# Ranks behind the picks, and one-hots stored as they are read, in the sort of a graph kernel

**Profile.** One profiled execution on the slowest core, in us unless ns is written; L12 is line 12 of the kernel. 1 busy time (PEld: TensorE's weight loads), 2 busy tenths in 40 slices (PEclk: granted clock), 3 DMA queues, 4 the chain that ended last, 5 costly groups with the idle time before them and its releaser, 6 DMA issues. The chain is left out here.

```text
span 20150.9 us, 69907 instructions
## 1 busy us (share of the span) xinstructions
PE 2485.5 (12%) x17889; PEld 2150.6 (11%) x17889; DVE 8577.0 (43%) x7106; ACT 2766.6 (14%) x1894; POOL 13608.3 (68%) x13469
## 2 busy tenths in 40 slices
PE   1211222222222211111150000000000000000000
PEld 0111222222222200000130000000000000000000
DVE  5666676676776566666621111111113222222223
ACT  0000100100100022222221111111110111111110
POOL 5665566666566566666537777777776777777775
PEclk7555555555555555555575555555555555555555
DMA  3111111111111133333321111111112222222221
GB/s 72 45 41 53 50 50 58 50 50 58 49 50 58 37 104 100 100 100 100 98 66 48 47 47 47 47 47 47 47 46 35 48 48 48 48 48 48 48 48 41
DMA packets 613752, 1142.94 MB, mean 57 GB/s; under 512 B 331103, under 2 KB 383040, under 8 KB 571200
## 3 DMA queue, kind: packets, MB, share of 16 engines
q0 software_dynamic: 430432, 388.76, 10.3%
q10 hardware_dynamic: 34560, 436.30, 5.3%
q1 hardware_dynamic: 148704, 317.25, 4.9%
HBM read 617.82 MB, written 523.59 MB: 57 GB/s over the span
## 5 line engine op out<-in xcount | busy, mean ns | idle before, releaser
L787 POOL DMA_INDIRECT by_src<-H,sort_place_i x3240 | 3141.7, 970 | 1963.2 <-DVE sort_place_i L857 992.2
L403 POOL DMA_INDIRECT rel_G<-rel_table,rel_idx x3240 | 3474.2, 1072 | 1313.8 <-issue 1033.2
L403 POOL DMA_INDIRECT att_G<-att_table,att_idx x3240 | 3419.3, 1055 | 1093.5 <-issue 1093.5
L403 POOL DMA_INDIRECT lead_rows<-h_table,wsum_idx x3120 | 2953.3, 947 | 1608.2 <-issue 938.4
L562 DVE SCALAR_TENSOR_TENSOR rel_Gf<-rel_Sf,rel_keep_first,rel_Gf 128x64 f32<-128x64 f32 x54 | 18.1, 334 | 4000.6 <-ACT rel_Gf L659 2159.7
L538 DVE TENSOR_TENSOR_SCAN att_near<-att_near,er_in 128x60 f32<-128x60 f32 x54 | 19.1, 354 | 3471.8 <-DMA att_G<-att_table,att_idx 3471.8
L934 PE MATMUL pG<-sort_cnt,sort_lowT 128*128 128x98 f32 x6480 | 1295.7, 364 | 893.0 <-DVE sort_prod L843 554.2
L439 DVE TENSOR_TENSOR wsum_low<-iota_b,wsum_parts 128x3840 fp8e4<-128x3840 bf16 x216 | 896.1, 4148 | 1105.0 <-remote 1035.6
L934 PEld LDWEIGHTS pG<-sort_cnt,sort_lowT 128*128 128x128 f32 x6480 | 1177.1, 272 | 901.5 <-DVE sort_prod L843 559.4
L706 PE MATMUL wsum_C<-wsum_high,wsum_low 128*128 128x98 fp8e4 x6480 | 715.7, 266 | 3985.2 <-issue 2858.6
L843 DVE TENSOR_TENSOR sort_prod<-pG,sort_high 128x392 f32<-128x392 f32 x810 | 453.2, 565 | 1495.2 <-remote 873.6
(11 more groups left out here) (389 smaller groups left out, 7818.2 us busy)
## 6 DMA issues: line engine op xcount, KB each, us to landing
scan_att<-att_S ACTq DMA_DIRECT2D x54, 1980.0 KB
scan_wsum<-wsum_S ACTq DMA_DIRECT2D x54, 1920.0 KB
sort_keys<-key_rows SPq DMA_DIRECT2D x54, 1920.0 KB
scan_pool<-pool_S ACTq DMA_DIRECT2D x72, 1440.0 KB
scan_rel<-rel_S ACTq DMA_DIRECT2D x54, 1920.0 KB
pool_row<-by_src SPq DMA_DIRECT2D x36, 1485.0 KB
sort_lows<-low_rows SPq DMA_DIRECT2D x54, 960.0 KB
sort_feat<-in_attr SPq DMA_DIRECT2D x54, 960.0 KB
```

Source lines behind the costliest of these rows:

```text
L403: pool.indirect_dma_start(out=G[s][:, j, :], out_offset=None, in_=table, in_offset=bass.IndirectOffsetOnAxis(ap=idx[s][:, j:j + 1], axis=0 ...
L787: pool.indirect_dma_start(out=by_src, out_offset=bass.IndirectOffsetOnAxis(ap=place_i[s][:, j:j + 1], axis=0), in_=row[s][:, j, :], in_off ...
```

**Old kernel.**

- time, median of 3 runs: 20174.07 us (20148.58 to 20181.76)
- the profiled execution: 20152.62 us, span 20150.9 us
- GpSimd busy in the span: 13608.3 us (68%)
- VectorE busy: 8577.0 us (43%)
- ScalarE busy: 2766.6 us (14%)
- TensorE matmul busy: 2485.5 us (12%)
- loads per column: `sort_keys`, `sort_lows`, `sort_feat`: 1920.0, 960.0, 960.0 KB
- granted TensorE clock, 3000 to 4500 us: 0.58

**Reference program.**

```python
def _L1_gnn_ref(x, edge_index, edge_attr, u, batch, W1, b1, W2, b2):
    row = edge_index[0]                     # src; the edges come ordered by dst
    seg_sum = jax.ops.segment_sum(edge_attr, row, num_segments=N)
    seg_max = jax.ops.segment_max(edge_attr, row, num_segments=N)
    ...
    h = jnp.concatenate([seg_sum, seg_max, seg_mean, u[batch]], axis=1)
    h = jax.nn.relu(h @ W1 + b1)
    return h @ W2 + b2
```

**Change tried.** The transposed one-hot `lowT` changes its layout from [P, 60, 128] to [P, 128, 60]; VectorE now reads `lows` and writes `lowT` in the order of memory, and TensorE takes its weights `lowT[:, :, j]` at a stride of 60 elements. The key comparison no longer overwrites `keys`; it reads them in order and writes, at a stride of 128 elements, into the memory of `lowT` (free after the picks), where the rank's sum then reads in order. The ranks come behind the picks in VectorE's queue. The loads have a semaphore each: that of `lows` starts when the one before has been turned into a one-hot, `feat` follows it, `keys` when the ranks are done.

```diff
-                lowT = sb("sort_lowT", [P, L, P], F32, c)
+                lowT = sb("sort_lowT", [P, P, L], F32, c)
...
+                            sp.wait_ge(ones_ready, k + 1)
+                            sp.sem_inc(loading, 1)
+                            sp.dma_start(lows[:].unsqueeze(1), every_low[:, bass.ds(k, 1), :]).then_inc(lows_loaded, 16)
+                            sp.wait_ge(rows_ready, k + 1)
+                            sp.sem_inc(loading, 1)
+                            sp.dma_start(feat[s][:], attr.rearrange("(p j) f -> p j f", p=P)[:, bass.ds(k * L, L), :]).then_inc(loaded[s], 16)
                             sp.wait_ge(ranked, k + 1)
+                            sp.sem_inc(loading, 1)
                             sp.dma_start(keys[:].unsqueeze(1), earlier_keys[:, bass.ds(k, 1), :]).then_inc(keys_loaded, 16)
-                            sp.dma_start(lows[:].unsqueeze(1), every_low[:, bass.ds(k, 1), :]).then_inc(keys_loaded, 16)
-
-                            sp.wait_ge(rows_ready, k + 1)
-                            sp.dma_start(feat[s][:], attr.rearrange("(p j) f -> p j f", p=P)[:, bass.ds(k * L, L), :]).then_inc(loaded[s], 16)
...
-                        dve.wait_ge(keys_loaded, 32 * k + 32)
-                        v.tensor_tensor(lowT[:], lows[:].rearrange("p (x j) -> p j x", j=L),
-                                        own_near.unsqueeze(2).to_broadcast([P, L, P]), ALU.is_equal).then_inc(ones_ready, 1)
+                        dve.wait_ge(lows_loaded, 16 * k + 16)
+                        v.tensor_tensor(lowT[:], lows[:].rearrange("p (x j) -> p x j", j=L),
+                                        own_near.unsqueeze(2).to_broadcast([P, P, L]), ALU.is_equal).then_inc(ones_ready, 1)

                     def rank_in_tile(k):

+                        dve.wait_ge(keys_loaded, 16 * k + 16)
                         by_row = keys[:].rearrange("p (x j) -> p x j", j=L)
-                        v.tensor_tensor(by_row, by_row, parts[:, 2, :].unsqueeze(1).to_broadcast([P, P, L]), ALU.is_equal).then_inc(matched, 1)
+                        match = lowT[:].rearrange("p x j -> p (x j)")
+                        v.tensor_tensor(match.rearrange("p (j x) -> p x j", j=L), by_row,
+                                        parts[:, 2, :].unsqueeze(1).to_broadcast([P, P, L]), ALU.is_equal).then_inc(matched, 1)
                         dve.wait_ge(matched, k + 1)
-                        v.tensor_reduce(rank[:], keys[:].rearrange("p (x j) -> p j x", j=L), AX, ALU.add).then_inc(ranked, 1)
+                        v.tensor_reduce(rank[:], match.rearrange("p (j x) -> p j x", j=L), AX, ALU.add).then_inc(ranked, 1)
...
                             one_hots(k)
-                            rank_in_tile(k)
                             for g in range(STEPS):
...
                             pick(k * STEPS + (STEPS - 1), s * STEPS + STEPS - 1, s)
+                            rank_in_tile(k)
                             hand_on(k, s)
...
-                            last = mm(pG[n % 3][:, w * HT:(w + 1) * HT], lowT[:, WAYS * g + w, :], cnt[n % 2][:, w * HT:(w + 1) * HT],
+                            last = mm(pG[n % 3][:, w * HT:(w + 1) * HT], lowT[:, :, WAYS * g + w], cnt[n % 2][:, w * HT:(w + 1) * HT],
                                       start=True, stop=True, skip_group_check=True)
...
-                            pe.wait_ge(ones_ready, k + 1)
+                            pe.wait_ge(ones_ready, k + 2)
```

More of the change, by code:

```diff
@@ L755, in scatter_by_source @@
                 scattered = [semaphore(f"scattered{s}") for s in range(2)]
-                (rows_ready, rows_used, split, parted, keys_loaded, matched, ranked, ones_ready, based, snapped, updated, summed,
+                (rows_ready, rows_used, split, parted, loading, keys_loaded, lows_loaded, matched, ranked, ones_ready, based, snapped, updated, summed,
                  picked, placed, place_ready, issuing) = (
-                    sem(n) for n in ("rows_ready", "rows_used", "split", "parted", "keys_loaded", "matched", "ranked", "ones_ready",
+                    sem(n) for n in ("rows_ready", "rows_used", "split", "parted", "loading", "keys_loaded", "lows_loaded", "matched", "ranked", "ones_ready",
                                      "based", "snapped", "updated", "summed", "picked", "placed", "place_ready", "issuing"))
@@ L864, in _ @@
                     v.tensor_copy(own_near, own_part[:]).then_inc(ranked, 1)
+                    dve.sem_inc(ones_ready, 1)
                     for n in range(2):
```

**Estimate beforehand.** VectorE's order was taken to set the pace, with GpSimd only a lower bound. Per column 6.4 + 7.7 - 6.5 = 7.6 us saved, times 54, 410 us: 19,760 us, between 19,350 and 20,230.

**Outcome.** The kernel now needs 7.8% more time.

| | before | after |
|---|---|---|
| time, median of 8 runs each | 20149.16 us | 21720.73 us |
| the profiled execution, span | 20150.9 us | 21738.3 us |
| VectorE busy in the span | 8577.0 us | 8237.4 us |
| TensorE matmul busy | 2485.5 us | 2920.0 us |
| granted TensorE clock, 3000 to 4500 us | 0.58 | 0.53 |

The changed kernel is slower: the ratio is 1.0779, 95% interval 1.0767 to 1.079. That is 1,572 us more. The 53 columns between the first and the last `sort_place_i` went from 5,002.0 to 6,548.0 us, so 1,546 us of it lie in the sort. VectorE works less and the kernel takes longer, so the time is in waits.

A forecast was written before the change was run, and what follows sets the result against it.

The forecast's parts named there:

- What sets the pace: In the sort: VectorE's order, about 68 us of work and 26 us of waits per column; GpSimd's 76 us only bounds.
- Who stops the picks: At the picks' start: 3,840 KB of loads landing cause 15.4 us of "remote" wait per column; half, 7.7 us, is saved.
- VectorE's savings: In each column: one-hot 5 us less, rank reduction 6.4 less, comparison up from 8.1 to 13.2; about 6.4 us saved.
- The look-ups that ran ahead: Three look-ups that ran ahead under the ranks now stand bare: 24 weight loads of 271 ns, 6.5 us more per column.
- The strided weights: In the picks: 120 TensorE weight loads per column take 0.1 to 0.2 us more each, 12 to 24 us; slower 0.24.

**Why the prediction was wrong.**

The main cause of the 1,572 us is the order. GpSimd's 60 scatters of a column take 77 us, in every one of the kernels that issue all of them. While they run, only about five of the 15 pick steps get through (5.8 and 5.2 on average), whether the picks begin 51 us into the column (before) or 26 us (after); the rest wait for the scatters' end. Before, that time held the ranks, two long VectorE instructions that ran on unhindered. Behind the picks the ranks stand in the open, and a column grew from 94.4 to 123.5 us. Moving the ranks alone, with everything else as before, cost 1,235 us of time, a ratio of 1.0611; leaving out 44 of the 60 scatters in the changed kernel brought its column down to 79.0 us, in one run.

Point by point:

- **What sets the pace.** The prediction took the scatters as a mere lower bound and VectorE's queue as the pace, so that each microsecond saved there counted. That step failed first. A column is the scatters' 77 us plus the tail behind them, 17.0 us before and 46.3 after. What VectorE does under the scatters is free; the order decides what is left for the tail. For moving the ranks behind the picks the prediction's sum had only 6.5 us of look-ups as a cost; alone the move cost 1,235 us, some 23 us per column, about as much as the ranks' 22.7 us.
- **Who stops the picks.** The prediction gave the "remote" waits to the 3,840 KB of loads at the start of the picks, and booked half of 15.4 us as saved. With the ranks behind the picks and all loads issued 30 us ahead of them, the waits were 37 us per column; with the loads where the change puts them and 16 of 60 scatters, there were none. The step had the wrong cause. The end of the waits in the trace of before already pointed to it: a wait of 23.05 us ended at 4000.73 us, 1 us after the last scatter.
- **VectorE's savings.** The sizes were right: 5.0 us on the one-hot (8.1 forecast and measured), 6.4 on the sum (8.1 forecast, 8.15 measured), 4.9 lost on the comparison (13.2 forecast, 13.0 measured). But 5.0 of these us lie under the scatters, where they buy nothing. Only the ranks became shorter where it counts, by 1.5 us, and the change itself had put them there.
- **The look-ups that ran ahead.** Booked at 6.5 us; what is left of them is at most 2.9 us, by which the last pick came later behind the scatters with the ranks moved alone (18.2 against 15.3 us after their end). The first steps run under the scatters in either order.
- **The strided weights.** The prediction named them as the way to lose, at 12 to 24 us per column, and held that the 271 ns of a load might cover them. Its "some 20,450 us" is the low end of that: in its own sum 12 us give 20,412 and 24 us give 21,060. They are nearly covered only while TensorE's clock is at its lower level (2.10 against 1.99 us for a look-up's eight passes; 2.03 against 1.09 at the upper one). The layout alone cost 365 us, ratio 1.0182, with the last pick 9.5 us later behind the scatters; on top of the moved ranks it is 5.5 us by difference (23.6 against 18.2), where the changed loads are in it too. So this way to lose was real, but the smaller part: the kernel became slower mainly by the moved ranks, for which the prediction had booked no cost of their own.

The parts in the tail, from 17.0 us: the order alone makes it 42.3; the slower picks then add 5.5 and the shorter ranks take off 1.5, which gives the 46.3 of the changed kernel. These parts are good to 2 or 3 us only, as the trace of before comes from runs of 20,149 us, and those beside the experiments took 20,296: the 365 us of the layout are 6.9 us per column, where the traces give 8.9.

How the scatters stop the steps is shown in part: the time is lost between TensorE and the engines that wait for it. ScalarE's copy of the histogram waits in the kernel for TensorE's signals alone, those of an update and of an earlier look-up, and VectorE's product for those of a look-up and for VectorE itself. In the changed kernel's timeline TensorE's update ends at 4018.38 us and its look-up at 4020.27, as far as the profile tells (it models the ends of matmuls):

```profile
4017.87 0.51 PE L933 MATMUL pC<-sort_high,sort_low 128*128 128x98 bf16 x4 [15.80 <-issue]
4018.18 2.09 PE L941 MATMUL pG<-sort_cnt,sort_lowT 128*128 128x98 f32 x8
4041.71 0.51 PE L933 MATMUL pC<-sort_high,sort_low 128*128 128x98 bf16 x4 [21.44 <-ACT sort_cnt L899]
```

ScalarE's copy, which needs that update, begins 22.8 us after its end, and TensorE goes on 0.06 us after the copy:

```profile
4041.17 0.48 ACT L899 COPY sort_cnt<-pC 128x392 f32<-128x392 f32 x1 [23.35 <-remote]
```

From 2000 to 5500 us, a product whose look-up ends while scatters run begins 6.8 us late on average and 29.1 us at most, counted from when both that look-up and VectorE's own work before it are done; where no scatter runs, 0.1 us at most. In the kernel before these are 3.2, 24.2 and 0.1 us. The other way TensorE is not held up: while scatters run, an update follows the copy that it waits for within 0.23 us. The long VectorE instructions, which need nothing from TensorE while they run, keep their durations. That the scatters are needed is shown; whether a matmul's end or its signal comes late, and by what path the scatters act on it, is not.

**What to carry to other kernels.**

Find the operation that sets the period, here the scatters, and ask which work can run under it at all: a few long instructions of one engine did, many short steps that wait for TensorE did not, so here the long ones belong under it and the steps behind. A wait with an unnamed releaser should be read by what ends together with it, over many columns, and by which signals the waiting instruction needs, before it is booked as a saving. And before a tile is stored in the order that suits its writer, count its readers: VectorE won 5 us per column once, TensorE paid in each of its 15 look-ups.

**What the runs showed of the hardware.**

- GpSimd's indirect scatters hold up the short steps of other engines: with 60 of them in a column steps wait up to 29.1 us, and with 16, over before the picks begin, at most 2.6 us. In the changed kernel the held-up instructions are those that wait for TensorE (up to 29.1 us after its look-up), not TensorE's own (at most 0.23 us after ScalarE's copy). The one wait of ScalarE that hangs on scatters by the kernel's text, before it fills the rows at the third step, was over by 27 us into the column.
- With weights at a stride of 240 bytes a look-up's eight passes took 2.03 us at TensorE's upper clock (granted 1.00, 2.4 GHz), and a step about 2.05; in order the eight passes took 1.09. At the lower clock (0.50, 1.2 GHz) they differ little, 2.09 against 1.99.
- VectorE took 13.1 us to read bytes at a stride of 60 and 8.1 in order, and 13.0 us to write at a stride of 512 bytes against 8.1 in order. The Trainium skill, page "SBUF — State Buffer", section "Door 1: The DMA port swizzle", says that accesses which leave a 16-byte line each time pay a penalty. The traces agree, for reading and for writing by these numbers, and for TensorE's weights by those above.
- In the column shown of the changed kernel TensorE ran look-ups and updates without a pause from 4041.7 to 4059.6 us and the granted clock stayed at 0.50. In the kernel before, with weights in order, it was 0.50 from 4098.6 to 4101 us and 0.93 from 4101 to 4109. With the layout changed alone (0.98 from 4028 to 4036 us), and in the changed kernel with 16 of 60 scatters (1.00 from 4083 to 4095), it did rise in the picks of a column, so strided weights don't forbid the rise. What kept it at the lower level is not shown.
